# Folding the last four heads' output weights behind the last values, in an eight-core attention and expert layer

## The diff under test

The last four heads' weights get buffers of their own (`oab_last`, `wo_last`) and loads of their own. GpSimd multiplies `wo_last` by the gate ahead of the fold, in place of gating that part of v2 behind it. The fold moves from pair 1 to behind the last values, with its eviction, and the output of pair 5 moves there too. ScalarE rounds expert 5 at pair 6 and expert 6 at pair 7. GpSimd subtracts expert 5 in two halves, with the factor of the second normalization between them and no wait for xn2, then expert 6, and expert 7 only behind the power of the routing. The second modulation's columns become 128 columns wide, in one block, and four filler products are gone.

```diff
+        oab_last, wo_last = sb("oab_last", [P, 4, KVL]), sb("wo_last", [P, 4, HID])
-        V2_BANKS, GA_BANK, GB_BANK = (4, 5, 5, 5), 4, 0
+        V2_BANKS, GA_BANK, GB_BANK = (4, 5, 5, 3), 4, 0
...
-            sp.dma_start(oab[:], oab_d).then_inc(ld["oab"], 16)
-            sp.dma_start(wo[:], wo_d).then_inc(ld["wo"], 16)
+            sp.dma_start(oab[:, 0:NH - 4], oab_d[:, 0:NH - 4]).then_inc(ld["oab"], 16)
+            sp.dma_start(wo[:, 0:NH - 4], wo_d[:, 0:NH - 4]).then_inc(ld["wo"], 16)
+            sp.dma_start(oab_last[:], oab_d[:, NH - 4:]).then_inc(ld["last"], 16)
+            sp.dma_start(wo_last[:], wo_d[:, NH - 4:]).then_inc(ld["last"], 16)
...
@@ ScalarE
             def upper(e):
-                act.wait_ge(v2_mm, 4)
+                act.wait_ge(v2_mm, 3)
...
-            uppers = ((), (0,), (), (1,), (2,), (3,), (), (5,))
+            uppers = ((), (0,), (), (1,), (2,), (3,), (5,), (6,))
             for p in range(NP):
                 take_first(p)
-                if p < 2:
-                    take_v2(2 + p)
+                if p == 0:
+                    take_v2(2)
...
+            take_v2(3)
             take_att(NP - 1)
-            upper(E - 2)
             upper(E - 1)
-            act.wait_ge(modb_mm, 3)
-            act.activation(mod_b[:, 0:2], ps[:, MODB_BANK, 0:2], ACT.Copy).then_inc(mod_done, 1)
+            act.wait_ge(modb_mm, 1)
+            second = ps[:, MODB_BANK, :].rearrange("p (n j) -> p n j", j=P)
+            act.activation(mod_b[:, 0:2], second[:, 0:2, 0], ACT.Copy).then_inc(mod_done, 1)
...
@@ VectorE
                 if p == NP - 2:
-                    dve.wait_ge(v2_mm, 4)
+                    dve.wait_ge(v2_mm, 3)
...
@@ GpSimd
             lower_queries(2)
-            gate_v2(3)
+            pool.wait_ge(ld["last"], 32)
+            pool.tensor_tensor(wo_last[:], wo_last[:], ga[:].unsqueeze(1).to_broadcast([P, 4, HID]),
+                               ALU.mult).then_inc(last_gated, 1)
             lower_queries(3)
-            for e in range(GATED):
+            for e in range(GATED - 1):
                 lower(e)
+
+            def half_lower(e, k):
+                return pool.tensor_tensor(w_parts[e][1][:, k], w_exp[e][:, k], w_parts[e][0][:, k].bitcast(F32), ALU.subtract)
+
+            pool.wait_ge(*upper_made(GATED - 1))
+            half_lower(GATED - 1, 0)
             second_factor()
-            pool.wait_ge(xn2_done, 1)
-            for e in range(GATED, E):
-                lower(e)
+            half_lower(GATED - 1, 1).then_inc(lo_done, 1)
+            lower(E - 2)
 
             pool.wait_ge(route, 7)
             pool.tensor_tensor(rs[:, 5:6], euler[:], rs[:, 4:5], ALU.pow).then_inc(rexp, 1)
+            lower(E - 1)
             pool.wait_ge(gb_done, 1)
...
@@ TensorE
+            def spread_columns(bank, wmod, first, count):
+                for n in range(count):
                     for k in range(KH):
-                        mm = pe.matmul(ps[:, bank, n * P:(n + 1) * P], wmod_a[:, k, first + n * P:first + (n + 1) * P],
+                        mm = pe.matmul(ps[:, bank, n * P:(n + 1) * P], wmod[:, k, first + n * P:first + (n + 1) * P],
                                        csil[:, k:k + 1].to_broadcast([P, P]), start=(k == 0), stop=(k == KH - 1))
...
             def output_of(p):
-                if p == 0:
+                if p < NP - 2:
+                    pe.wait_ge(v2_gated, p // 2 + 1)
+                else:
                     pe.wait_ge(v2_done, 4)
-                pe.wait_ge(v2_gated, p // 2 + 1)
...
-                if p == 1:
-                    fold_v2(3)
                 if p >= 1:
                     turn_att(p - 1)
-                if p >= 2:
+                if 2 <= p < NP - 1:
                     output_of(p - 2)
...
                 values(p)
+            fold_v2(3)
+            turn_att(NP - 1)
+            output_of(NP - 3)
             output_of(NP - 2)
+            output_of(NP - 1).then_inc(o_mm, 1)
             pe.wait_ge(csil_done, 1)
             pe.wait_ge(exp_b, NP - 1)
-            second_columns((0,))
-            turn_att(NP - 1)
-            second_columns((1,))
-            output_of(NP - 1).then_inc(o_mm, 1)
-
+            spread_columns(MODB_BANK, wmod_b, 2 * HID, 2 * KH).then_inc(modb_mm, 1)
             modulation(GB_BANK, wmod_b[:, :, HID:2 * HID]).then_inc(gb_mm, 1)
-            second_columns((2, 3))
-            keep_warm(4, REST_BANK)
             pe.wait_ge(xn2_done, 1)
```

More of the change, by code:

```diff
@@ L169, in build @@
         ps = ctx.enter_context(nc.psum_tensor("ps", [P, 8, BANK], F32))
-        ld = {n: sem("ld_" + n) for n in ("small", "mod_ca", "mod_sa", "win", "ident", "mask", "rope", "kab", "wqp", "oab", "wo",
+        ld = {n: sem("ld_" + n) for n in ("small", "mod_ca", "mod_sa", "win", "ident", "mask", "rope", "kab", "wqp", "oab", "wo", "last",
                                           "mod_b", "wqn0", "wqn1", "xk_q", "xk0", "xk1")}
@@ L189, in build @@
                              "qt_act", "qt_dve", "qpart_done", "qe_done"))
+        last_gated = sem("last_gated")
         v2_mm, v2_done, v2_gated, ga_mm, ga_step, gb_mm, gb_step, modb_mm = (sem(n) for n in (
@@ L462, in _ @@
             act.activation(table_s[:], ident[:, 0:1], ACT.Silu).then_inc(table_done, 1)
+            take_v2(3)
             take_att(NP - 1)
-            upper(E - 2)
             upper(E - 1)
-            act.wait_ge(modb_mm, 3)
-            act.activation(mod_b[:, 0:2], ps[:, MODB_BANK, 0:2], ACT.Copy).then_inc(mod_done, 1)
-            act.activation(mod_b[:, 2:4], ps[:, MODB_BANK, 2:4], ACT.Copy, bias=1.0).then_inc(mod_done, 1)
+            act.wait_ge(modb_mm, 1)
+            second = ps[:, MODB_BANK, :].rearrange("p (n j) -> p n j", j=P)
+            act.activation(mod_b[:, 0:2], second[:, 0:2, 0], ACT.Copy).then_inc(mod_done, 1)
+            act.activation(mod_b[:, 2:4], second[:, 2:4, 0], ACT.Copy, bias=1.0).then_inc(mod_done, 1)
             act.wait_ge(mod_done, 3)
@@ L917, in modulation @@
                 return mm
[L919 to L924, removed]
             def keep_warm(n, bank=WARM_BANK):
@@ L930, in _ @@
             pe.wait_ge(set_done, 1)
-            def spread_columns(bank, first):
-                for n in range(KH):
+            def spread_columns(bank, wmod, first, count):
+                for n in range(count):
                     for k in range(KH):
-                        mm = pe.matmul(ps[:, bank, n * P:(n + 1) * P], wmod_a[:, k, first + n * P:first + (n + 1) * P],
+                        mm = pe.matmul(ps[:, bank, n * P:(n + 1) * P], wmod[:, k, first + n * P:first + (n + 1) * P],
                                        csil[:, k:k + 1].to_broadcast([P, P]), start=(k == 0), stop=(k == KH - 1))
@@ L940, in _ @@
             pe.wait_ge(ld["mod_ca"], 16)
-            spread_columns(CA_BANK, HID).then_inc(mod_mm, 1)
+            spread_columns(CA_BANK, wmod_a, HID, KH).then_inc(mod_mm, 1)
             keep_warm(2, FRONT_BANK)
@@ L967, in _ @@
             pe.wait_ge(ld["mod_sa"], 16)
-            spread_columns(SA_BANK, 0).then_inc(mod_mm, 1)
+            spread_columns(SA_BANK, wmod_a, 0, KH).then_inc(mod_mm, 1)
             pe.wait_ge(wc_done, 2)
@@ L1039, in fold_v2 @@
                     pe.wait_ge(qabs_done, 2)
-                else:
-                    pe.wait_ge(v2_done, b)
+                elif b == 2:
+                    pe.wait_ge(v2_done, 2)
+                else:
+                    pe.wait_ge(ld["last"], 32)
+                    pe.wait_ge(last_gated, 1)
                 for i in range(2):
                     for odd in range(2):
-                        h = 4 * b + 2 * i + odd
-                        mm = pe.matmul(ps[KVL * odd:KVL * odd + KVL, V2_BANKS[b], i * HID:(i + 1) * HID], oab[:, h, :], wo[:, h, :],
+                        h = 2 * i + odd
+                        left, right = (oab[:, 4 * b + h], wo[:, 4 * b + h]) if b < 3 else (oab_last[:, h], wo_last[:, h])
+                        mm = pe.matmul(ps[KVL * odd:KVL * odd + KVL, V2_BANKS[b], i * HID:(i + 1) * HID], left, right,
                                        start=True, stop=True)
@@ L1063, in first_gate @@
                 modulation(GA_BANK, wmod_b[:, :, 0:HID]).then_inc(ga_mm, 1)
-            def second_columns(ns):
-                columns(MODB_BANK, wmod_b, 2 * HID, ns).then_inc(modb_mm, 1)
             turn_keys(0)
```

## What the kernel has to compute

```python
mod = (silu(c) @ wmod).reshape(1, 6, 1, 256)        # sa, ca, ga, sb, cb, gb
ga, gb = bounded(ga), bounded(gb)                   # sign * max(|g|, 0.25)
h = layernorm(x) * (1 + ca) + sa                    # x: 1024 tokens x 256
q = rmsnorm(h @ wq_a.T) @ wq_b.T                    # 16 heads, 128 + 64 (rotary)
kv, k_pe = rmsnorm(ckv[:, :64]), rope(ckv[:, 64:])  # ckv = h @ wkv_a.T
scores = (q_nope @ q_absorb @ kv.T + q_pe @ k_pe.T) * SCALE   # causal
att = softmax(scores) @ kv                          # 64 wide for each head
x = x + ga * ((att @ out_absorb.T) over heads @ wo.T)
h = layernorm(x) * (1 + cb) + sb
top 2 of 8 experts by h @ gate, softmax of the two  # combine_w
x = x + gb * sum_e combine_w[e] * (silu(h @ wi_0[e]) * (h @ wi_1[e])) @ wo_e[e]
```

## Baseline

| quantity | value |
|---|---|
| median time of 3 runs | 112.47 us |
| profiled execution | 112.49 us |
| its span on the slowest core (core 1) | 110.7 us |
| spans of the 8 cores | 108.5 to 110.7 us |
| granted TensorE clock of core 1 | 0.985 |
| busy PE / DVE / ACT / POOL | 102.3 / 74.5 / 66.2 / 61.1 us |
| chain that ended last | PE 75%, DVE 10%, DMA 6%, ACT 3% |

### Profiler output for the unedited kernel

The page is one execution under the profiler, slowest core; times in us unless marked ns, Lnnn a source line. Parts: engine busy times, 40 slices in busy tenths (PEclk is TensorE's granted clock), DMA queues, the critical chain, the costliest instruction groups (busy, mean ns, idle before and its releaser), DMA issues.

```text
span 110.7 us, 2436 instructions; the slowest of 8 cores (108.5 to 110.7 us)
## 1 busy us (share of the span) xinstructions
PE 102.3 (92%) x882; PEld 84.4 (76%) x882; DVE 74.5 (67%) x218; ACT 66.2 (60%) x167; POOL 61.1 (55%) x54
## 2 busy tenths in 40 slices
PE   6839989999989999999999999999899999999990
PEld 6839868957447968787888899987698878688990
DVE  0104649459868799999979978787845498624471
ACT  4143055165179569698997979898699411236430
POOL 0001005708392079995392066849699797997420
PEclk9985999999999999999999999999999999999999
DMA  2799999999999999993000000000000000000001
GB/s 14 150 314 327 318 294 279 394 338 343 299 336 357 339 351 321 338 348 131 0 0 6 0 0 6 0 3 0 0 6 0 3 0 0 0 6 3 0 0 47
DMA packets 4172, 15.69 MB, mean 142 GB/s; under 512 B 576, under 2 KB 1600, under 8 KB 3904
## 3 DMA queue, kind: packets, MB, share of 16 engines
q1 hardware_dynamic: 3872, 15.44, 43.1%
q10 hardware_dynamic: 288, 0.10, 0.4%
HBM read 15.40 MB, written 0.13 MB: 140 GB/s over the span
## 4 chain that ended last, share of the span: by engine, by line
PE 75%; DVE 10%; DMA 6%; ACT 3%; issue 3%; DVEq 0%; ACTq 0%
PE ps L1088 7%; DMA wmod_a<-in_wmod_a 6%; PE ps L1159 5%; PE ps L1282 5%; PE ps L1260 5%; PE ps L1153 5%; PE ps L1106 4%; PE ps L1121 4%; PE ps L1045 4%; PE ps L1000 4%; PE ps L994 3%; PE ps L951 3%; PE ps L1131 3%; PE ps L1185 3%; PE ps L1003 2%
## 5 line engine op out<-in xcount | busy, mean ns | idle before, releaser
L878 POOL TENSOR_TENSOR lo_first<-w_first,w_hi 128x1536 fp32r<-128x1536 f32 x4 | 13.8, 3456 | 10.5 <-ACT w_hi L420 10.5
L800 POOL TENSOR_TENSOR rstd<-var_e,half_neg 128x4 f32<-128x4 f32 (+1 forms) x3 | 2.6, 869 | 17.1 <-DVE var_e L534 17.1
L399 ACT ACTIVATE probs<-ps,neg_use 128x128 f32<-128x128 f32 x32 | 9.1, 368 | 1.1 <-DVE neg_use L656 1.0
L490 ACT ACTIVATE act_hi<-ps 128x256 fp32r<-128x256 f32 x8 | 3.1, 384 | 9.1 <-PE ps L1269 9.1
L1153 PEld LDWEIGHTS ps<-v_either,probs_t 128*128 128x128 f32 x48 | 6.3, 190 | 2.2 <-issue 1.2
L928 PE MATMUL ps<-warm_mat 128*128 128x128 f32 x38 | 7.0, 348 | 1.0 <-DVE k_tok L507 1.0
L774 DVE TENSOR_TENSOR act_lo<-ps,act_hi 128x256 fp32r<-128x256 f32 x8 | 3.4, 425 | 6.2 <-ACT act_hi L490 5.9
L1159 PE MATMUL ps<-k_tok,probs_t 128*64 128x65 f32 x192 | 7.4, 226 | 0.0
L1153 PE MATMUL ps<-v_either,probs_t 128*128 128x130 f32 x48 | 6.9, 280 | 0.5 <-DVE q_all L671 0.4
L928 PEld LDWEIGHTS ps<-warm_mat 128*128 128x128 f32 x38 | 6.4, 259 | 1.0 <-DVE k_tok L507 1.0
L1159 PEld LDWEIGHTS ps<-k_tok,probs_t 128*64 128x64 f32 x192 | 6.2, 137 | 1.0
(11 more groups left out here) (222 smaller groups left out, 303.5 us busy)
## 6 DMA issues: line engine op xcount, KB each, us to landing
w_first<-in_w_exp SPq DMA_DIRECT2D x4, 768.0 KB, 26.0
wo<-in_wo SPq DMA_DIRECT2D x1, 2048.0 KB, 23.6
wqn<-in_wqn SPq DMA_DIRECT2D x2, 768.0 KB, 14.0
wqn<-in_w_exp SPq DMA_DIRECT2D x2, 768.0 KB, 24.5
x_tok<-in_xk SPq DMA_DIRECT2D x2, 512.0 KB, 7.9
wmod_b<-in_wmod_b SPq DMA_DIRECT2D x1, 1024.0 KB, 17.3
x_t<-in_w_exp SPq DMA_DIRECT2D x1, 768.0 KB, 25.2
x_tok<-in_w_exp SPq DMA_DIRECT2D x1, 768.0 KB, 27.4
```

Of the source, the lines that this page charges most:

```text
L399: act.activation(probs[:, p % 2, u * P:(u + 1) * P], sx(p % 2)[:, u * P:(u + 1) * P], ACT.Exp, bias=bias[:, u:u + 1]).then_inc(exp_x, 1)
L878: pool.tensor_tensor(w_parts[e][1][:, :, parts], w_exp[e][:, :, parts], w_parts[e][0][:, :, parts].bitcast(F32), ALU.subtract).then_inc(lo ...
```

## Measured

New time over old: 1.0603, so slower.

| | before | changed |
|---|---|---|
| median time (same chip, 4 runs each) | 112.43 us | 119.65 us |
| ratio of the times, 95% interval | | 1.0603 (1.0497 to 1.0709) |
| profiled execution | 112.49 us | 119.17 us |
| its span on the slowest core | 110.7 us (core 1) | 117.4 us (core 2) |
| chain that ended last, share of PE / DVE | 75% / 10% | 49% / 21% |

What follows compares the result with a forecast made beforehand. It took TensorE alone as the bound from 45 to 75 us. Second normalization -0.3, then +1.3 - 1.45 + 1.6, gave +1.15 us, or +0.3 if the last product isn't held; weighted +0.7: 113.2 us, range 111.4 to 114.1.

Steps and rivals of the forecast that it cites:

- term for the routing: Behind the loop, GpSimd's new order holding VectorE: h_lo +1.3, comparison -1.45, last product of the weights +1.6 us.
- Step 1: From 45 to 75 us TensorE alone sets the pace, so moving the last four heads' fold gains 1.0 us.
- Step 2: Pair 1: no cost was booked for the new GpSimd product of the last output weights holding VectorE.
- Step 3: From 45 to 75 us ScalarE also loses an eviction, so the whole 1.0 us of the fold counts as gained.
- Step 4: TensorE's granted clock: the prediction had no term for it.
- Step 5: Last pair: last values about 0.45 us later; behind them fold and evictions take about 0.25 us more.
- Step 6: Second normalization to routing: h_lo held, +1.3; comparison free, -1.45; last product held by expert 7's subtraction, +1.6 us.

## Afterwards

### Why the prediction was wrong, and by how much each step

The prediction was 113.2 us, range 111.4 to 114.1, with slower as the likeliest side. The time was 119.65 us. That it named slower as likeliest rests on its term for the routing, which is 1.72 us of what was lost; without that term its sum is a gain of 0.3 us.

**The main cause.** While GpSimd runs a long elementwise instruction on SBUF, a VectorE instruction that reads SBUF in one of the forms held here and comes second waits until GpSimd's is over. The change made this happen in the first pairs of heads, on the path that sets the end. With the gate's product moved to where VectorE is free, GpSimd's old order behind the loop, and one wait that lets VectorE's small products go ahead of expert 0's subtraction, the kernel with the fold still behind the last values took 112.99 us beside 111.70 for the kernel before. Without that one wait it took 117.34 beside 111.61. And in the kernel before, one added GpSimd product of 128x1024 elements that nobody waits for made the time 4.5% longer (3.5 to 5.5), 116.49 to 118.96 us beside 111.61. In the changed kernel, on a core at full clock, the time from pair 0's values to pair 2's grew by 3.69 us through these holds, though the fold was gone from it, and the routing by 1.72 us.

The Trainium skill's page "SBUF — State Buffer", section "Who interferes with whom", states that the two engines share a port pair as a lock for the whole instruction, that a VectorE instruction with two SBUF inputs meets a GpSimd instruction that reads SBUF, and that issue order decides who blocks. The traces agree: a product of 12 elements took 3.42 us when it came 0.03 us after GpSimd's subtraction and 0.17 when it came before, and reductions from PSUM under such a subtraction kept their 0.69 us.

**Step 1, the fold lies on TensorE's path and its 1.0 us is gained: wrong.** The chain of waits gave TensorE from 45 to 75 us without a gap, and the prediction took that for the bound. In pair 1 VectorE was just as late as TensorE, and the fold filled what would have been TensorE's wait for it. With the fold gone and no hold but the 0.47 us below, the time from pair 0's values to pair 1's was 6.29 us against 5.81, with TensorE waiting 0.63 us for VectorE, and from pair 1's to pair 2's 4.97 against 4.98. Gained: nothing. The hold does not hide a gain either: in the kernel before, VectorE's last copy for pair 1's values ended 0.15 us ahead of them (52.82 and 52.97 us), and with the gate's product moved and GpSimd's old order, where TensorE did wait for that copy, 0.14 us ahead (51.05 and 51.19). So taking out the fold could gain about 0.01 us, by an estimate from these two. A chain that runs through a busy engine does not tell filler from bound; the row to look at was VectorE's, busy without a pause from 45 to 55 us and done just when TensorE went on.

**Step 2, what stands in GpSimd's row for pair 1: left out.** The prediction used the holding of VectorE for the routing and put it at nothing where the change adds a new GpSimd instruction. The product of the last output weights and the gate took 2.60 us in place of 1.29 us for gating that part of v2. Above all it came earlier: the gating had waited for ScalarE's eviction and started when VectorE's selection of queries (q_e) was over, and the new product waits for none and starts 0.11 us behind the first of its three products. These took 3.86 us instead of 1.27, and pair 0 to pair 1 grew by 2.60 us.

**Step 3, ScalarE loses an eviction, so it is relieved: right, and it did harm.** The eviction took 0.69 us, and its wait for the fold is gone too. ScalarE rounds expert 0 earlier, and GpSimd's subtraction starts 7.54 us behind pair 0's values instead of 8.26 (gate's product elsewhere). One ScalarE copy put back in that place gave back 0.36 of these 0.72 us, and the time did not fall (117.83 us beside 117.34 without the copy); that the other half is the wait for the fold is read from the traces and was not run. VectorE's 128x12 product moved the other way, from 7.43 to 7.91 us, because GpSimd's subtraction for the last queries now follows straight on and holds a q_e product for 0.47 us. A margin of 0.83 us became -0.37, and the product took 3.09 us instead of 0.17. In the changed kernel the late VectorE met only the end of that subtraction (1.37 us for the addition), and pair 1 to pair 2 grew by 1.09 us. This is why moving the gate's product alone gained nothing, 119.0 us: pair 0 to 1 fell by 2.1 us and pair 1 to 2 rose by 1.7.

**Step 4, the clock: left out.** TensorE's waits ahead of pair 1's values, 2.75 to 3.02 us, came ahead of a fall of the granted clock on four of the eight cores; the other four kept it behind waits of 2.76 and 2.77 us. The windows of the changed kernel's core 2:

```profile
50.00:55.00 5.00, 2.25 (x15) 1.80 (x15) 4.92 (x7) 3.59 (x8) 4.15 (x3) 0.88 0.65 241
55.00:60.00 5.00, 5.00 (x40) 4.61 (x40) 3.44 (x9) 0.73 (x2) 2.13 (x1) 0.50 0.00 0
60.00:65.00 5.00, 5.00 (x54) 4.39 (x53) 4.02 (x14) 3.82 (x12) 0.00 (x0) 0.94 0.02 3
```

(Columns: stretch, length, busy time and instructions of PE, PEld, DVE, ACT and POOL, granted clock, DMA share, GB/s.) TensorE was busy for 2.25 of 5 us, and then ran 5 us at 0.50, the 1.2 GHz level. The Trainium skill, "TensorE: Matmul & The Clock Gate", section "What's actually happening", names 1.2 and 2.4 GHz as the two states; the trace agrees with its 0.50 and 1.00. Pair 1 to pair 2 took 7.78 us there and 6.07 on a core that kept its clock: 1.71 us on the core that sets the time. The slowest core had a mean clock of 0.984 in the run of 118.51 us and of 0.971 in the three of 119.17 to 120.44.

**Step 5, the last pair and what stands behind its values: right in sum, the parts the other way round.** Forecast +0.45 us for the last values, which come late since ScalarE rounds expert 5 ahead of a copy that they need, and +0.25 behind them for the fold, its eviction and the small evictions: 0.7 us. Measured 0.55 us (27.06 against 26.51), and 0.56 with the other losses removed. Of it 0.12 us came ahead of the last values (22.42 us from pair 2's values to the last ones, 22.30 before) and 0.43 behind them (4.64 us from the last values to the residual sum, 4.21 before).

**Step 6, the routing: near in sum, with one hold missed and one misplaced.** From the residual sum to the last product of the routing the prediction had +1.45 us (h_lo, the small part of the normalized tokens, +1.3; a comparison no longer held -1.45; a product held by expert 7's subtraction +1.6), of which it booked 1.0 as a weighted value. Measured: +1.72 (11.15 against 9.43). The subtraction h_lo ended 4.43 us behind the power that gives the factor of the second normalization, where 4.5 was forecast and 3.18 the time before: +1.25. The way there was another. The prediction had it ready at 1.95 us and then held for long; but the normalization itself (xn2) was held, 1.88 us instead of 0.41, since GpSimd's half subtraction started 0.07 us ahead of it, and h_lo took 1.00 us, less than its 1.23 before. From there to the end of the comparison it was -1.16: the comparison took 0.23 us instead of 1.62, but VectorE now waited 0.24 us for TensorE ahead of it. The rest took 1.63 us longer, as forecast; the held product was the one ahead of the last, 1.86 us instead of 0.23. With GpSimd's old order all of it went back to 9.42 us.

On a core at full clock the sum is 2.60 + 1.09 + 0.55 + 1.72 = 5.96 us; the clock adds up to 1.7, and the medians differ by 7.2. The forecast had 0.7 of it (-1.0 + 0.7 + 1.0), since for the stages up to pair 2's values it booked -1.0, where 2.60 + 1.09 = +3.69 was measured.

### What to carry to other kernels

When a change adds or moves a GpSimd instruction, write down its length and list VectorE's SBUF-reading instructions in that stretch and what follows them: the cost can be the whole length for 12 elements, and which one starts first can be a matter of hundredths of a microsecond. Where that order matters, fix it with a wait (here one wait was worth 4.3 us) and do not leave it to phases that any other edit shifts, even the removal of work. Before booking the removal of a step as a gain, ask what the engines would wait for without it, and how long ago that was ready: here it was ready at the very moment, and the step of 1.01 us stood in a wait and looked like the bound in the chain.

### What the runs showed of the hardware

- A 128x12 VectorE instruction took 0.17, 1.37, 3.10 or 3.42 us, by when GpSimd's 3.43 us subtraction started. The three that were held ended 0.02 to 0.03 us behind GpSimd's end.
- Also held were products of three inputs (128x256 in q_e, 128x8 in the routing) and a 128x256 operation with one tensor and two per-row scalars (xn2, 1.88 instead of 0.41 us). Not held were reductions from PSUM (0.69 us at 54.46 in the changed kernel), copies from PSUM (0.23 us at 53.96, both under GpSimd's subtraction of 53.70) and a 128x1 operation (0.15 us at 98.30, under GpSimd's subtraction of 98.11).
- A TensorE wait of 2.58 us was followed by a lower clock on some cores and not on others of the same execution: with the gate's product moved and GpSimd's old order behind the loop, pair 1 to pair 2 took 7.78 us on core 2 (mean clock 1.0) and 9.90 us on core 0 (0.971).
